# Output projection, norm, residual and next norm: tile-by-tile chain against a pipeline over three PSUM pairs

## What was changed

Both projections become a software pipeline over token tiles. TensorE writes tile i into one of three pairs of PSUM banks (it was two). VectorE takes mean and variance straight from PSUM with bn_stats, GpSimd forms rstd and -mean*rstd, ScalarE normalises out of PSUM, VectorE adds to the residual; for tiles 0 to 7 VectorE takes the next norm's statistics at once, ScalarE makes the normed rows, TensorE transposes them between projection tiles and ScalarE copies them into `xT`. Tiles 8 to 15 do their next norm during the first up products. In layer 1 the output bias enters as three more bf16 rows of the product, `owT`, the bias and the first four weight pieces are loaded during the last pair of heads, and the ternary scales are formed there. In layer 0 the first weight pieces are loaded, and four of them quantised, while the pipeline runs. Buffers move in SBUF accordingly. The diff's core (allocations, constants and the removed helpers, which stand above, are left out):

```diff
+def po_pair(k, i):
+    return ff_pair(k, i + 1)
+def post_tensor(e, k, b):
+    attn, w, tag = ((k.attn, k.w_ob, "lnq"), (k.attn1, k.owT, "lnd"))[b]
+    rows = k.s[("v_nm", "v_at")[b]]
+    e.wait_ge(k.s[("w_o", "w_lo")[b]], 16)
+    if b:
+        e.wait_ge(k.s["v_ob"], 8)
+        e.wait_ge(k.s["v_al"], 5)
+    for i in range(NT):
+        if i % 4 == 0:
+            e.wait_ge(rows, 29 + i // 4)
+        if i == 1 and b == 0:
+            e.wait_ge(rows, 32)
+        if i >= 3:
+            e.wait_ge(k.s["a_pn"], 16 * b + i - 2)
+        for n2 in range(2):
+            out = po_pair(k, i)[:, n2 * 512:(n2 + 1) * 512]
+            for c in range(NCH):
+                m = e.matmul(out, attn[:, c * S + i * 128:c * S + (i + 1) * 128],
+                             w[:, c * D + n2 * 512:c * D + (n2 + 1) * 512],
+                             start=(c == 0), stop=(c == 7 and b == 0))
+            if b:
+                m = e.matmul(out, k.ones_b[0:65, :], k.oR[:, n2 * 512:(n2 + 1) * 512], start=False, stop=True)
+            m.then_inc(k.s["t_o"], 1)
+        if 4 <= i < 12:
+            if i == 4:
+                e.wait_ge(rows, 32)
+                if b:
+                    e.wait_ge(k.s["v_cp"], 32)
+            post_transpose(e, k, b, i - 4)
+        if i == 13 and b == 0:
+            e.wait_ge(k.s["a_b"], 1)
+            e.wait_ge(k.s["a_tp"], 7)
+            e.transpose(k.tp32, k.b1f[:], k.identF[0:32, 0:32]).then_inc(k.s["t_b"], 1)
+def post_transpose(e, k, b, t):
+    tag = FF[b]["tag"]
+    pt = k.tp_ps[t % 2]
+    e.wait_ge(k.s["a_lnx"], LN_BASE[tag] + t + 1)
+    if t >= 2:
+        e.wait_ge(k.s["a_tp"], 16 * b + t - 1)
+    for c in range(NCH):
+        m = e.transpose(pt[:, c * 128:(c + 1) * 128],
+                        k.tp_ln[tag][t % 2][:, c * 128:(c + 1) * 128], k.identB[:])
+    m.then_inc(k.s["t_tp"], 1)
+def post_statistics(e, k, b, i):
+    f, n = k.ffn[b], 16 * b + i
+    bn = k.pbn[i % 2]
...
+        e.wait_ge(k.s["v_pa"], n - 1)
+    for h in range(2):
+        e.wait_ge(k.s["t_o"], 2 * n + h + 1)
+        e.bn_stats(bn[:, h * 6:h * 6 + 6], po_pair(k, i)[:, h * 512:(h + 1) * 512]).then_inc(k.s["v_ps"], 1)
+    e.wait_ge(k.s["v_ps"], 2 * n + 2)
+    e.bn_aggr(f.pmv[:, 2 * i:2 * i + 2], bn[:]).then_inc(k.s["v_pa"], 1)
+def post_residual(e, k, b, i):
+    f, x = k.ffn[b], k.xs[:, i * D:(i + 1) * D]
+    if b == 0 and i % 4 == 0:
+        e.wait_ge(k.s[f"xr{i // 4}"], 64)
+    e.wait_ge(k.s["a_pn"], 16 * b + i + 1)
+    e.tensor_tensor(x, x, f.o[i % 2][:], ALU.add).then_inc(k.s["v_xa"], 1)
+def post_next(e, k, b, i):
+    f, n = k.ffn[b], 16 * b + i
+    bn = k.xbn[i % 2]
+    if n >= 2:
+        e.wait_ge(k.s["v_xg"], n - 1)
+    e.wait_ge(k.s["v_xa"], n + 1)
+    for h in range(2):
+        e.bn_stats(bn[:, h * 6:h * 6 + 6], k.xs[:, i * D + h * 512:i * D + (h + 1) * 512]).then_inc(k.s["v_xs"], 1)
+    e.wait_ge(k.s["v_xs"], 2 * n + 2)
+    e.bn_aggr(f.lmv[:, 2 * i:2 * i + 2], bn[:]).then_inc(k.s["v_xg"], 1)
+def post_quantise(e, k, t):
+    f = k.ffn[0]
+    e.wait_ge(k.s["g_ln"], t + 1)
+    if t >= 2:
+        e.wait_ge(k.s["a_lnx"], LN_BASE["lnq"] + t - 1)
+    e.tensor_scalar(f.xq[t % 2][:], k.xs[:, t * D:(t + 1) * D], f.lmv[:, 2 * t:2 * t + 1],
+                    f.lsc[:, t:t + 1], ALU.subtract, ALU.mult).then_inc(k.s["v_xq"], 1)
+def post_vector(e, k, b):
+    f = k.ffn[b]
+    for i in range(NT):
+        post_statistics(e, k, b, i)
+        if i:
+            post_residual(e, k, b, i - 1)
+            if i - 1 < 8:
+                post_next(e, k, b, i - 1)
+        if b == 0 and 2 <= i < 10:
+            post_quantise(e, k, i - 2)
+        if b == 0 and i == 11:
+            v = k.s["v_b"]
+            e.memset(k.row0[:], 0.0).then_inc(v, 1)
+            e.memset(k.B2R[:], 0.0).then_inc(v, 1)
+            e.wait_ge(k.s["b_ld"], 32)
+            e.tensor_scalar(k.b1i[:], k.b1r[:], 64.0, None, ALU.mult).then_inc(v, 1)
+            e.tensor_scalar(k.b2i[:], k.b2r[:], 64.0, None, ALU.mult).then_inc(v, 1)
+            e.wait_ge(v, 4)
+            e.memset(k.row0[0:1, :], 1.0).then_inc(v, 1)
+            e.tensor_scalar(k.B2R[0:1, :], k.b2i[:], 1.0 / 64.0, None, ALU.mult).then_inc(v, 1)
+        if i >= 12:
+            ff_weight(e, k, b, i - 12)
+    if b == 0:
+        e.wait_ge(k.s["t_b"], 1)
+        e.tensor_copy(f.B16[:], k.tp32).then_inc(k.s["v_b"], 1)
+        e.wait_ge(k.s["v_b"], 7)
+    post_residual(e, k, b, 15)
+def post_normalise(e, k, b, i):
+    f, n = k.ffn[b], 16 * b + i
+    e.wait_ge(k.s["g_pn"], n + 1)
+    if n >= 2:
+        e.wait_ge(k.s["v_xa"], n - 1)
+    e.activation(f.o[i % 2][:], po_pair(k, i), AF.Identity, bias=f.pnm[:, i:i + 1],
+                 scale=f.prs[:, i:i + 1]).then_inc(k.s["a_pn"], 1)
+def post_rows(e, k, b, t):
+    f, tag = k.ffn[b], FF[b]["tag"]
+    if t >= 2:
+        e.wait_ge(k.s["t_tp"], LN_BASE[tag] + t - 1)
+    row = k.tp_ln[tag][t % 2]
+    if b == 0:
+        e.wait_ge(k.s["v_xq"], t + 1)
+        e.activation(row[:], f.xq[t % 2][:], AF.Identity, scale=1.0 / 16.0).then_inc(k.s["a_lnx"], 1)
...
+        e.wait_ge(k.s["g_ln"], 16 + t + 1)
+        e.activation(row[:], k.xs[:, t * D:(t + 1) * D], AF.Identity, bias=f.lnm[:, t:t + 1],
+                     scale=f.lsc[:, t:t + 1]).then_inc(k.s["a_lnx"], 1)
+def post_turned(e, k, b, t):
+    f = k.ffn[b]
+    e.wait_ge(k.s["t_tp"], LN_BASE[FF[b]["tag"]] + t + 1)
+    e.activation(f.xT[t // 8][:].rearrange("p (c k) -> p c k", k=1024)[:, :, (t % 8) * 128:(t % 8 + 1) * 128],
+                 k.tp_ps[t % 2].rearrange("p (c k) -> p c k", k=128), AF.Identity).then_inc(k.s["a_tp"], 1)
+def post_scalar(e, k, b):
+    f = k.ffn[b]
...
+        post_normalise(e, k, b, i)
+        if 3 <= i < 11:
+            post_rows(e, k, b, i - 3)
+        if 5 <= i < 13:
+            post_turned(e, k, b, i - 5)
+        if b == 0 and i == 12:
+            e.wait_ge(k.s["v_b"], 3)
+            e.activation(k.b1f[:], k.b1i[:], AF.Identity, scale=0.25).then_inc(k.s["a_b"], 1)
+        if b == 0 and i >= 13:
+            ff_quant2_act(e, k, b, f, i - 13)
+    if b == 0:
+        ff_quant2_act(e, k, b, f, 3)
+def post_roots(e, k, b, i):
+    f, n, c = k.ffn[b], 16 * b + i, slice(i, i + 1)
+    e.wait_ge(k.s["v_pa"], n + 1)
+    e.tensor_scalar(f.pvv[:, c], f.pmv[:, 2 * i + 1:2 * i + 2], EPS_LN, None, ALU.add).then_inc(k.s["g_pp"], 1)
+    e.wait_ge(k.s["g_pp"], 2 * n + 1)
+    e.tensor_tensor(f.prs[:, c], f.pvv[:, c], k.nhalf[:, 0:1], ALU.pow).then_inc(k.s["g_pp"], 1)
+    e.wait_ge(k.s["g_pp"], 2 * n + 2)
+    e.tensor_scalar(f.pnm[:, c], f.pmv[:, 2 * i:2 * i + 1], f.prs[:, c], -1.0, ALU.mult,
+                    ALU.mult).then_inc(k.s["g_pn"], 1)
+def post_scales(e, k, b, t):
+    f, c, g = k.ffn[b], slice(t, t + 1), k.s["g_q"]
+    m = 2 * t if b == 0 else 32 + 6 * t
+    mean, var = f.lmv[:, 2 * t:2 * t + 1], f.lmv[:, 2 * t + 1:2 * t + 2]
+    e.wait_ge(k.s["v_xg"], 16 * b + t + 1)
+    e.tensor_scalar(f.lvv[:, c], var, EPS_LN, None, ALU.add).then_inc(g, 1)
+    if b:
+        e.tensor_tensor(f.lsv[:, c], var, k.phalf[:, 0:1], ALU.pow).then_inc(g, 1)
+        m += 1
+    e.wait_ge(g, m + 1)
+    e.tensor_tensor(f.lrs[:, c], f.lvv[:, c], k.nhalf[:, 0:1], ALU.pow).then_inc(g, 1)
+    e.wait_ge(g, m + 2)
+    if b == 0:
+        e.tensor_scalar(f.lsc[:, c], f.lrs[:, c], 16.0, None, ALU.mult).then_inc(k.s["g_ln"], 1)
+        return
+    e.tensor_scalar(f.liv[:, c], f.lsv[:, c], f.lrs[:, c], float(EPS_RMS), ALU.mult, ALU.add).then_inc(g, 1)
+    e.wait_ge(g, m + 3)
+    e.tensor_tensor(f.lsv[:, c], f.liv[:, c], k.mone[:, 0:1], ALU.pow).then_inc(g, 1)
+    e.wait_ge(g, m + 4)
+    e.tensor_tensor(f.lsc[:, c], f.lrs[:, c], f.lsv[:, c], ALU.mult).then_inc(g, 1)
+    e.wait_ge(g, m + 5)
+    e.tensor_scalar(f.lnm[:, c], mean, f.lsc[:, c], -1.0, ALU.mult, ALU.mult).then_inc(k.s["g_ln"], 1)
+def post_gpsimd(e, k, b):
+    for i in range(NT):
+        post_roots(e, k, b, i)
+        if 2 <= i < 10:
+            post_scales(e, k, b, i - 2)
...
 def ff_sync(e, k, b):
     f = k.ffn[b]
-    e.wait_ge(k.s["t_o"], NT * (b + 1))
-    for i in range(64):
-        if i == NRAW and b == 0:
-            e.wait_ge(k.s["v_ch"], PO_BASE_V["po0"] + NT * PO_V["po0"])
-            e.wait_ge(k.s["a_ch"], PO_BASE_A["po0"] + NT * PO_A["po0"])
+    if b == 0:
+        e.wait_ge(k.s["t_i"], l0_steps(k)[-1].n + 1)
+    for i in range(4 if b else 0, 64):
+        if i >= NRAW:
+            e.wait_ge(k.s["v_q1"], b * 64 + i - NRAW + 1)
+        ff_raw(e, k, b, i)
+        if i == NRAW - 1:
+            e.wait_ge(k.s["v_nm"], 32)
             e.dma_start(out=k.b1r[:], in_=k.h["b1"].rearrange("(c p) -> c p", p=128)).then_inc(k.s["b_ld"], 16)
             e.dma_start(out=k.b2r[:], in_=k.h["b2"].rearrange("(o d) -> o d", o=1)).then_inc(k.s["b_ld"], 16)
-        if i >= NRAW:
-            e.wait_ge(k.s["v_q1"], b * 64 + i - NRAW + 1)
-        e.dma_start(out=f.raw[i % NRAW][:].rearrange("p (k m) -> p k m", m=256 if i < 32 else 512),
```

(161 more changed lines are left out.)

279 lines of the change are left out of this document (53 added, 226 removed).

## The computation

```python
def block(x, attention, ffn):
    x = x + layernorm(attention(layernorm(x)))   # attention ends in ctx @ W_O (layer 1: + out_b)
    x = x + layernorm(ffn(layernorm(x)))
    return x
# layer 0: causal latent attention with RoPE; FFN with fixed-point rounding of input, weights, hidden
# layer 1: full attention, 16 heads; FFN with ternary weights, input and hidden divided by their RMS, GELU
def fixed_quant(x, width, frac):                 # layer 0 FFN input: (8, 4)
    return clip(round(x * 2**frac), -2**(width-1), 2**(width-1) - 1) / 2**frac
def ternary(w):                                  # layer 1 FFN; alpha is a mean over the whole weight
    return sign(w) * (abs(w) > 0.5 * mean(abs(w)))
```

## Where the time went without the edit

| what | value |
|---|---|
| time, median of 3 (range) | 2670.84 us (2670.2 to 2671.42) |
| profiled execution, own time | 2670.22 us |
| its span, slowest core (all cores) | 2668.4 us (2660.5 to 2668.4) |
| PE / PEld busy | 2204.8 us (83%) / 859.4 us (32%) |
| DVE / ACT / POOL busy | 1456.6 us (55%) / 1364.4 us (51%) / 182.6 us (7%) |
| chain that ended last | PE 63%, DVE 16%, ACT 8%, issue 8%, DMA 3%, POOL 1% |

### One profiled run, no edit

One profiled execution on the slowest core, in us unless ns is written; L12 is line 12 of the kernel. 1 busy time (PEld: TensorE's weight loads), 2 busy tenths in 40 slices (PEclk: granted clock), 3 DMA queues, 4 the chain that ended last, 5 costly groups with the idle time before them and its releaser, 6 DMA issues.

```text
span 2668.4 us, 37675 instructions; the slowest of 8 cores (2660.5 to 2668.4 us)
## 1 busy us (share of the span) xinstructions
PE 2204.8 (83%) x11920; PEld 859.4 (32%) x12051; DVE 1456.6 (55%) x2344; ACT 1364.4 (51%) x1417; POOL 182.6 (7%) x355
## 2 busy tenths in 40 slices
PE   2678888895559997998499999999966549999995
PEld 1322222222224443443243333333312124444442
DVE  2467677667866325402544565565546867645312
ACT  1256767682246423301309999999972246206502
POOL 2100000000001111000100000000000001122002
PEclk9799999997869999999599999999997869999997
DMA  7121000140046741221301222222220047742223
GB/s 180 20 54 25 15 15 15 23 133 0 4 147 213 253 157 49 71 75 44 48 9 52 65 68 64 68 68 64 64 57 15 0 128 220 259 162 72 80 71 146
DMA packets 134020, 218.40 MB, mean 82 GB/s; under 512 B 28755, under 2 KB 64387, under 8 KB 133830
## 3 DMA queue, kind: packets, MB, share of 16 engines
q1 hardware_dynamic: 98310, 168.27, 20.7%
q0 software_dynamic: 35520, 47.72, 7.6%
HBM read 180.56 MB, written 41.94 MB: 83 GB/s over the span
## 4 chain that ended last, share of the span: by engine, by line
PE 63%; DVE 16%; ACT 8%; issue 8%; DMA 3%; POOL 1%; DVEq 0%; ACTq 0%; POOLq 0%; SPq 0%
PE psA L985 10%; PE psB L1017 8%; PE psA L1017 8%; PE psB L985 5%; PE psB L1476 5%; PE psA L1526 4%; PE psA L598 4%; PE psB L1538 3%; PE psB L1542 3%; ACT pbuf L792 3%; PE psB L617 2%; PE psA L1501 2%; ACT pbuf L1704 2%; DMA w_krsb<-w_krs 2%; PE psB L621 2%
## 5 line engine op out<-in xcount | busy, mean ns | idle before, releaser
L1704 ACT ACTIVATE pbuf<-psA,negb 128x1024 bf16<-128x1024 f32 x512 | 549.0, 1120 | 33.2 <-PE psA L1526 31.7
L792 ACT ACTIVATE pbuf<-psA,nb 128x1024 bf16<-128x1024 f32 (+1 forms) x320 | 300.9, 984 | 115.2 <-PE psA L598 112.6
L985 PE MATMUL psA<-xT,wb 128*128 128x512 bf16 x1366 | 315.7, 385 | 24.6 <-DVE hscr L1228 15.2
L1017 PE MATMUL psA<-wb,hbuf 128*128 128x512 bf16 x1003 | 264.2, 381 | 2.4 <-DVE s_ss L1252 1.3
L1017 PE MATMUL psB<-wb,hbuf 128*128 128x512 bf16 x1006 | 263.9, 381 | 0.9
L1526 PE MATMUL psA<-qpair,kpair 64*128 64x512 bf16 x1024 | 200.3, 386 | 10.1 <-ACT pbuf L1704 4.4
L1538 PE MATMUL psB<-pbuf,v_km 128*64 128x512 bf16 x1024 | 200.4, 385 | 4.5 <-ACT pbuf L1704 0.4
L985 PEld LDWEIGHTS psA<-xT,wb 128*128 128x128 bf16 x1408 | 138.5, 99 | 192.5 <-issue 35.2
L1542 PE MATMUL psB<-pbuf,ones 128*64 128x512 bf16 x1024 | 198.2, 380 | 0.0
L712 DVE TENSOR_SCALAR pbuf<-pbuf 128x1024 bf16<-128x1024 bf16 (+1 forms) x320 | 118.9, 373 | 112.1 <-ACT pbuf L792 111.9
L872 POOL DMA_DIRECT2D wq_scr<-wb x128 | 73.8, 576 | 1182.1 <-ACT wb L1068 813.7
(11 more groups left out here) (236 smaller groups left out, 3003.1 us busy)
## 6 DMA issues: line engine op xcount, KB each, us to landing
wq_scr<-wb POOLq DMA_DIRECT2D x128, 256.0 KB, 4.6
wb<-wq_scr SPq DMA_DIRECT2D x128, 256.0 KB, 2.6
wraw<-w1t SPq DMA_DIRECT2D x32, 512.0 KB, 4.8
wraw<-w2t SPq DMA_DIRECT2D x32, 512.0 KB, 5.2
al_wf<-wupt SPq DMA_DIRECT2D x64, 256.0 KB, 2.8
al_wf<-wdnt SPq DMA_DIRECT2D x64, 256.0 KB, 2.6
wraw<-wupt SPq DMA_DIRECT2D x32, 512.0 KB, 5.8
wraw<-wdnt SPq DMA_DIRECT2D x32, 512.0 KB, 4.8
```

Of the source, the lines that this page charges most:

```text
L792: e.activation(k.pbuf[it.e % NP0][:].rearrange("p (h c) -> p h c", c=512)[:, :, it.off:512], slot.rearrange("p (h c) -> p h c", c=512)[:, ...
L985: mm = e.matmul(ff_pair(k, hc)[:, th * 512:(th + 1) * 512], f.wb[(p * 64 + 2 * hg + c // 4) % NW][:, (c % 4) * 256 + hx * 128:(c % 4) * 25 ...
L1017: return e.matmul(ff_bank(k, tt), f.hbuf[:, hc * 1024 + tt * 128:hc * 1024 + (tt + 1) * 128], w[:, (hc % 2) * 512:(hc % 2 + 1) * 512], sta ...
L1704: e.activation(k.pbuf1[n % NP1][:], k.psA[:, (n % 2) * 1024:(n % 2 + 1) * 1024], AF.Exp, scale=1.0, bias=k.negb[j % 2][:]).then_inc(k.s["a ...
```

## Measured

Run time went down by 6.3%.

| | before | after |
|---|---|---|
| time, median (range) of 4 runs each | 2670.52 us (2668.88 to 2671.42) | 2501.57 us (2500.2 to 2503.64) |
| span by core | 2660.5 to 2668.4 us | 2490.2 to 2498.6 us |

The ratio is 0.9369 with a 95% interval of 0.9352 to 0.9385: 169 us less. All times are of runs in which neither die was slowed; of the later kernel that quantises one tile later there was no such run, so for it the text uses only the trace of core 0, whose die was undisturbed.

The account below looks back on a forecast made before the run. VectorE was taken to bound the path between attention and FFN. From 2671 us, minus 86 in layer 0, minus 104 in layer 1, plus 5 in the first up products, it predicted 2486 us, range 2450 to 2535.

Parts of the forecast that it names:

- VectorE sets the pace: Between attention and FFN, VectorE's work per tile was taken to limit both layers; TensorE needs only 3.45 us a tile once warm.
- GpSimd's longer string of one-column steps: Layer 1 between attention and FFN: expected to give the same pace as layer 0, 5.5 us a tile.
- Layer 0, 86 us forecast: Layer 0 between attention and FFN: the stretch of 169 us was to gain about 86 us.
- The pipeline was forecast at some 83 us: Projection to first up product: 16 us fill, eight tiles at 5.7 us, four at about 4, 4 us drain; 82 to 85 us.
- the pace of the tiles in the middle: Projection pipeline: eight tiles counted at 5.7 us each; VectorE's operations, aggregations and semaphore gaps estimated at 5.5 us in layer 0.
- the end: End of the projection pipeline: four tiles at about 4 us each and 4 us of drain.
- Layer 1, 104 us forecast: Layer 1 between attention and FFN: 189 us was to gain about 104 us, including the 16.2 us owT load moved under attention.
- the 85 us left for it: Layer 1's projection pipeline: each layer was forecast to need some 82 to 85 us.
- charged 5 us in the sum: First up products: statistics, quantising and PSUM copies of tiles 8 to 15 nearly fill VectorE and ScalarE, costing 5 us.
- The forecast's way to slower: Projection pipeline serialises through five engines, 12 and 14 us a tile, 192 and 224 us, about 2730 us; chance of slower 0.03.
- The milder rival: TensorE stays at 1.2 GHz through the gaps: 9 us a tile, about 2590 us; no separate chance given.

## Review

### Why the prediction was right, and where its sizes were off

**The main cause.** The kernel got 169 us faster (2670.5 to 2501.6 us) because the path between each attention and its FFN shrank, 79.2 us in layer 0 and 106.9 us in layer 1 on core 0; some 17 us of this are lost again outside that path. Two causes share this about evenly. With the same operations but VectorE finishing each tile before it looks at the next, the kernel took 2582.3 us: 81 us of the gain need the overlap of tiles. The other 88 us came without that overlap, from what else the change brings. The trace shows two large parts of it. VectorE's busy time in the two stretches (from the first projection matmul, or in layer 1 before the change from the load of its weights, to the first up product) fell from 272.8 to 130.1 us, of which 18.5 us come back in the first up products. And layer 1's projection starts at once instead of behind the load of its weights and the broadcast of its bias, 21.8 us. Without the overlap, layer 0 kept 38 us and layer 1 72 us of what the path from the last softmax reciprocals to the first up product had gained. How much each part is worth alone was not tried.

**VectorE sets the pace: right before the change, only in part after it.** That is read from the trace for the kernel before: VectorE was busy for 137.9 of 169.1 us in layer 0's stretch. After the change it is idle for 27 us in each stretch, and with some 33 and 28 us more VectorE work in them they grew by only 13.4 and 8.7 us. In layer 0 part of the limit is its wait for GpSimd's scales: with the quantising one tile later the stretch fell from 95.0 to 88.5 us. In layer 1 it waits for TensorE's tiles, and with two pairs of banks that stretch grew by 8.9 us. The forecast had expected GpSimd's longer string of one-column steps to set the pace there, and in the middle the trace agrees. For tiles 6 to 10 GpSimd waits for no other engine: its ten steps a tile run one behind another, and the first of them comes every 5.93 us. ScalarE's normalising (L430) waits for them; the rows and the copy into `xT` stand behind it on ScalarE, TensorE's transposes (L348) wait for that copy, and the projection tile stands behind the transposes. So the tile comes late. From the timeline of the changed kernel, where L478 is the first step of a tile and L508 the last of the string before it:

```profile
1957.13 1.20 DVE L370 TENSOR_TENSOR xs<-xs,po 128x1024 f32<-128x1024 f32 x1
1957.17 1.30 POOL L508 TENSOR_SCALAR s_lnm<-s_lmv,s_lsc 128x1 f32<-128x1 f32 x1 [0.17 <-POOL s_lsc L506]
1958.55 0.23 POOL L478 TENSOR_SCALAR s_pvv<-s_pmv 128x1 f32<-128x1 f32 x1
...
1960.08 1.21 ACT L430 ACTIVATE po<-psA,s_pnm,s_prs 128x1024 f32<-128x1024 f32 x1 [2.68 <-POOL s_pnm L482]
...
1963.09 1.31 POOL L508 TENSOR_SCALAR s_lnm<-s_lmv,s_lsc 128x1 f32<-128x1 f32 x1 [0.17 <-POOL s_lsc L506]
1963.47 0.61 PE L348 MATMUL psB<-s_identB,tp_lnf 128*128 128x128 bf16 x8 [1.43 <-ACT xT L453]
...
1964.49 0.23 POOL L478 TENSOR_SCALAR s_pvv<-s_pmv 128x1 f32<-128x1 f32 x1
```

No run shortened that string alone.

**Layer 0, 86 us forecast, 79.2 measured.** The pipeline was forecast at some 83 us and took 95.0 us from its first projection matmul. The start of that matmul before the attention's last reciprocals, which the sum did not have, gave 5 us back. One mis-sized term is the pace of the tiles in the middle, forecast at 5.7 us. They came every 6.3 us (VectorE's statistics of tile 3 to those of tile 11, 618.89 to 669.49 us), 5 us more over eight tiles. VectorE's operations and gaps took some 5.2 us of that, a little less than the 5.5 us estimated; the wait for GpSimd, 1.1 us a tile, was not in the sum. The other is the end: from the statistics of tile 11 to the first up product it took 24.7 us (669.49 to 694.16 us) in place of some 20.

**Layer 1, 104 us forecast, 106.9 measured.** The sum is close, in part by luck. Over the same tiles, 3 to 11, the pace was 6.2 us (1924.97 to 1974.81 us) against 5.7 forecast, with the slowest tile while TensorE waits for the first normed rows and a steady 5.9 us behind it. The stretch took 88.4 us, 3 us more than the 85 us left for it. That the projection starts in the last reciprocals of attention gave more than that back.

**The first up products, charged 5 us in the sum: 14.7 us in layer 1, none in layer 0.** The reason given, that VectorE and ScalarE would be nearly full there, failed as well as the size. They were busy for 94 and 82 of 130 us. The loss was a ring: VectorE's statistics, GpSimd's seven one-column steps, ScalarE's rows, which stand ahead of the GELU that frees TensorE's banks, and the squares that VectorE's next work waits for. With rows, transposes and copies one group later, and nothing else changed, the pass took 115.7 in place of 130.1 us, the kernel 2486.4 us.

**Not in the sum: 4.4 us in the attention of layer 1.** From its first score to its last reciprocals it took 591.6 in place of 587.2 us. The chain of waits runs there through the last weight pieces for the ternary scales, now loaded and summed at twice the pace among the other early loads. This is read from the trace and was not tried. The total, 15.6 us above the forecast, is roughly what four misses add up to: about 7 us in layer 0, 9 in the first up products and 4 in the attention, less 3 in layer 1.

**The rivals.** The forecast's way to slower was a loop in which each tile pays the chain through all five engines. When VectorE finished each tile before the next, a chain through VectorE, GpSimd and ScalarE did appear (136.0 and 122.9 us), but shorter than the 192 and 224 us put on the full one, and the kernel stayed faster than before. The milder rival, TensorE staying at 1.2 GHz through the gaps and a time of about 2590 us, did not come: its granted clock was 0.91 and 0.96 of full speed in the two stretches.

**The early transposes and the third pair of banks.** With the eight early transposes behind all sixteen projection tiles the kernel took 2516.9 us, 15 us more: 1.5 us in layer 0, where the loop over tiles pays back what the hidden tail saves, and 14.3 us in layer 1. The third pair of banks was worth 12 us (2513.4 us without it), 8.9 us of it in layer 1's stretch.

### What to carry to other kernels

When a chain of short steps across engines is turned into a pipeline, price the round trip of every result that comes back to the engine that started it, and put a full tile of other work between; one tile more of distance gave 6.5 us here, one group more 14.4 us, at no cost in work. Busy shares of 72% on VectorE and 63% on ScalarE in a pass do not say that there is no loss: a ring through a cheap engine can hold all of them. Early loads and hidden tails are worth what is left after the loop that hides them has paid, which is best read as two numbers, loop and tail.

### What the runs showed of the hardware

One of GpSimd's one-column steps took about five times as long when it started during VectorE's residual add. From the timeline of the changed kernel, 630 to 645 us:

```profile
631.89 1.23 DVE L370 TENSOR_TENSOR xs<-xs,po 128x1024 f32<-128x1024 f32 x1
632.09 1.10 POOL L478 TENSOR_SCALAR s_pvv<-s_pmv 128x1 f32<-128x1 f32 x1 [3.05 <-DVE s_pmv L362]
633.22 1.28 DVE L381 BATCH_NORM_STATS2 xbn<-xs 128x6 f32<-128x512 f32 x2
633.34 0.57 POOL L480 TENSOR_TENSOR s_prs<-s_pvv,s_nhalf 128x1 f32<-128x1 f32 x1
```

The add of one column starts during VectorE's residual add and ends with it; the next step, under bn_stats, takes 0.57 us. In the kernel where VectorE finishes each tile before the next, VectorE is idle at that moment; the second step takes 568 ns there too, and the first 217 ns in place of 977 ns (its groups by form, 600 to 737 us):

```profile
L476 POOL TENSOR_SCALAR s_pvv<-s_pmv 128x1 f32<-128x1 f32 x16 | 3.5, 217 | 531.7 <-DVE s_pmv L362 531.7
```

Spans on GpSimd are rough, but starts agree: the second step began 1.25 us after the first under the residual add, and 0.36 us after it without (625.65 and 626.01 us of that kernel). GpSimd's busy time in layer 0's stretch is 42.0 us with the overlap of tiles and 26.7 us without it, for nearly the same instructions. The Trainium skill, "GPSIMD Engine Reference", section "1. Specifications", has GpSimd's access to SBUF shared with VectorE, with contention when a VectorE instruction has two SBUF inputs or runs in a 2-port mode. The trace agrees for two inputs: 1.10 us under the residual add, 0.22 us without it. Layer 1's last step of the string shows the same, 1.30 us under the residual add (1957.17 us, above) and 264 ns on the mean without the overlap. So the overlap that hides GpSimd's steps also lengthens them. The 0.8 us that one of them lost in layer 0 would make up most of the 1.1 us that VectorE waited in each tile; that is arithmetic, and no run took the slow add away.
